# Another order of the attention stage's operations, and other PSUM banks for them, in a three-layer decoder kernel

**Profiler page.** One profiled execution on the slowest core, in us unless ns is written; L12 is line 12 of the kernel. 1 busy time (PEld: TensorE's weight loads), 2 busy tenths in 40 slices (PEclk: granted clock), 3 DMA queues, 4 the chain that ended last, 5 costly groups with the idle time before them and its releaser, 6 DMA issues.

```text
span 1622.8 us, 27855 instructions
## 1 busy us (share of the span) xinstructions
PE 1466.0 (90%) x10404; PEld 898.9 (55%) x10404; DVE 1195.7 (74%) x2027; ACT 900.8 (56%) x1448; POOL 770.9 (48%) x693
## 2 busy tenths in 40 slices
PE   6889898988789888587999999999999999999984
PEld 2357666676544444243665566556646664666454
DVE  3669697889569999877776667667766776667657
ACT  3448676767543544455556555655555565556542
POOL 3427272823221324887465446544744474456412
PEclk8889898979699999788999999999999999999997
DMA  9510010003101110210100010001100010001002
GB/s 287 191 53 3 29 53 29 27 28 105 53 31 48 53 53 2 77 53 13 40 27 26 27 40 27 26 27 35 32 26 27 27 40 27 27 27 37 4 1 104
DMA packets 68165, 74.72 MB, mean 46 GB/s; under 512 B 9013, under 2 KB 46517, under 8 KB 67009
## 3 DMA queue, kind: packets, MB, share of 16 engines
q1 hardware_dynamic: 67456, 68.73, 13.1%
q10 hardware_dynamic: 576, 4.19, 0.7%
HBM read 49.66 MB, written 10.49 MB: 37 GB/s over the span
## 4 chain that ended last, share of the span: by engine, by line
PE 65%; DVE 16%; issue 10%; ACT 4%; POOL 4%; SPq 1%; DVEq 0%; DMA 0%; ACTq 0%; POOLq 0%
PE banks L1169 49%; PE banks L914 8%; DVE nmf L1548 3%; PE banks L968 2%; PE banks L1023 1%; PE banks L1007 1%; PE banks L985 1%; DVE wk L1668 1%; DVE top L1672 1%; DVE plo L1562 1%; ACT pf L1261 1%; DVE attf L1679 1%; POOL mid L891 1%; POOL xsum L818 1%; PE banks L1116 1%
## 5 line engine op out<-in xcount | busy, mean ns | idle before, releaser
L1169 PE MATMUL banks<-xc,w 128*128 128x512 f16 x2688 | 588.8, 381 | 17.1 <-ACT banks L1212 17.1
L1169 PEld LDWEIGHTS banks<-xc,w 128*128 128x128 f16 x2688 | 263.6, 98 | 336.8 <-ACT banks L1212 23.2
L1169 PE MATMUL banks<-wd,mid 128*128 128x256 f16 x2688 | 296.5, 273 | 3.4 <-POOL mid L891 2.0
L1169 PEld LDWEIGHTS banks<-wd,mid 128*128 128x128 f16 x2688 | 262.8, 98 | 38.0 <-issue 2.5
L891 POOL TENSOR_TENSOR mid<-m,mid 128x512 f16<-128x512 f32 x64 | 74.6, 1165 | 315.5 <-ACT mid L1212 315.4
L1212 ACT ACTIVATE banks<-banks 128x512 f32<-128x512 f32 x192 | 108.3, 578 | 186.6 <-PE banks L1169 186.6
L891 POOL TENSOR_TENSOR mid<-msum,mid 128x512 f16<-128x512 f32 x128 | 186.0, 1472 | 0.0
L789 POOL TENSOR_TENSOR plo<-pf,phi 128x1280 f16<-128x1280 f32 x24 | 63.8, 2658 | 182.0 <-ACT phi L1212 182.0
L1493 DVE SCALAR_TENSOR_TENSOR w<-stage,w 128x512 f16<-128x512 f32 (+1 forms) x56 | 63.0, 1164 | 103.6 <-ACT w L1212 103.6
L1212 ACT ACTIVATE mid<-msum 128x512 f16<-128x512 f32 x128 | 81.1, 633 | 86.2 <-DVE msum L1855 30.0
L1548 DVE TENSOR_REDUCE nmf<-banks 128x1 f32<-128x512 f32 (+3 forms) x256 | 106.9, 481 | 4.7 <-PE banks L987 4.2
(11 more groups left out here) (252 smaller groups left out, 2940.1 us busy)
## 6 DMA issues: line engine op xcount, KB each, us to landing
stage<-w_fold SPq DMA_DIRECT2D x24, 256.0 KB, 3.0
stage<-in_Wg SPq DMA_DIRECT2D x24, 256.0 KB, 3.1
stage<-in_Wu SPq DMA_DIRECT2D x24, 256.0 KB, 3.1
stage<-in_Wd SPq DMA_DIRECT2D x24, 256.0 KB, 2.8
vcat<-vnext SPq DMA_DIRECT2D x8, 528.0 KB, 5.2
x_in<-in_x SPq DMA_DIRECT2D x4, 1024.0 KB, 6.9
x_res<-in_x SPq DMA_DIRECT2D x4, 1024.0 KB, 6.1
c_raw<-in_ctx SPq DMA_DIRECT2D x4, 1024.0 KB, 5.6
```

Of the source, the lines that this page charges most:

```text
L1169: mm = nc.tensor.matmul(out, l(x, i), r(y, i), start=start and i == 0 and j == 0, stop=stop and i == k - 1 and j == 2, skip_group_check=True)
```

**Old kernel.**

- time, median of 3 runs: 1623.98 us (1619.18 to 1624.6)
- profiled execution: 1624.6 us, span 1622.8 us
- PE busy: 1466.0 us (90%)
- DVE busy: 1195.7 us (74%)
- ACT busy: 900.8 us (56%)
- POOL busy: 770.9 us (48%)
- granted TensorE clock, mean: 0.941

**Reference program.**

```python
def attn(x, Wq, Wkv_down, Wk_up, Wv_up):            # x: (4, 512, 512)
    q = (x @ Wq).reshape(B, S, 16, 32).transpose(0, 2, 1, 3)
    c_kv = x @ Wkv_down                              # (4, 512, 128)
    k = (c_kv @ Wk_up).reshape(B, S, 16, 32).transpose(0, 2, 1, 3)
    v = (c_kv @ Wv_up).reshape(B, S, 16, 32).transpose(0, 2, 1, 3)
    # rotary position embedding on the last 24 of the 32 columns of q and k
    ...
    scores = where(causal, -inf, einsum('bhqd,bhkd->bhqk', qf, kf) * scale)
    out = einsum('bhqk,bhkd->bhqd', softmax(scores), v)
    return out.transpose(0, 2, 1, 3).reshape(B, S, E)

x = layernorm(x + attn(x, Wq, Wkv_down, Wk_up, Wv_up))
x = layernorm(x + cross_attention(x, ...))
x = layernorm(x + experts(x, ...))
```

**Modification.** The lists of the four engines in the loop of stage A are put into another order, and the steps that share banks 6 and 7 are dealt to them in another way. The set of steps is the same. On PE a body now begins with `xT.0 xT.1 bk.0` in place of `k1.0 bk.0`; `ln.0` stands in the middle of ACT's and DVE's lists instead of near their ends; POOL's `lo.5` comes after `rope.5`. The lists for the start stay, but their steps take the new banks. The last hunk names the first step that is not in the start's list, `q0.0`.

```diff
--- before.py
+++ after.py
@@ -66,16 +66,16 @@
 A_KIND = {"mTn": "mT"}
 A_PER = {"xT": DT, "c": 1, "row": 2 * TT, "v": TT, "q0": TT, "k0": TT, "q1": TT, "k1": TT, "mT": H // G, "pv": H}
 A_BANK = {"xT": (6, 7, 6, 7),
-          "q1": (6, 7, 6, 7),
-          "k1": (7, 6, 7, 6),
-          "row": (6, 7, 6, 6, 6, 7, 6, 6),
-          "c": (7,),
-          "pv": (7, 6, 7, 7, 7, 7, 7, 6, 6, 7, 6, 7, 6, 6, 7, 6),
-          "mT": (None, 7, 6, 6),
-          "v": (7, 6, 7, 7),
-          "q0": (6, 6, 7, 6),
-          "k0": (7, 7, 6, 7),
-          "mTn": (7,)}
+          "q1": (6, 6, 7, 6),
+          "k1": (7, 7, 7, 6),
+          "row": (6, 7, 7, 7, 6, 7, 6, 7),
+          "c": (6,),
+          "pv": (7, 7, 7, 7, 6, 6, 7, 6, 6, 6, 7, 7, 7, 7, 7, 7),
+          "mT": (None, 6, 7, 7),
+          "v": (6, 6, 6, 6),
+          "q0": (6, 6, 7, 7),
+          "k0": (7, 6, 7, 6),
+          "mTn": (6,)}
 
 
 def steps(text):
@@ -84,24 +84,28 @@
 
 
 A_PE = steps("""
-    k1.0 bk.0 q1.0 q1.1 bq.5 xT.0 xT.1 bk.1 xT.2 xT.3 bq.6 k1.1 k1.2 bk.2 q1.2 c.0 row.0 row.1 bq.7 q1.3 k1.3 bk.3 pv.0 row.2
-    mT.1 bq.8 pv.1 v.0 bk.4 bq.9 row.3 pv.2 bq.10 v.1 pv.3 bk.5 v.2 row.4 bq.11 pv.4 bk.6 row.5 mT.2 bq.12 bk.7 k0.0 row.6
-    pv.5 row.7 bq.13 bk.8 q0.0 pv.6 pv.7 bk.9 q0.1 k0.1 bq.14 k0.2 bq.15 q0.2 q0.3 bk.10 k0.3 pv.8 bk.11 mT.3 pv.9 bqn.0 bk.12
-    bqn.1 pv.10 bqn.2 pv.11 bk.13 v.3 bqn.3 bk.14 pv.12 mTn.0 bqn.4 bk.15 pv.13 pv.14 pv.15
+    xT.0 xT.1 bk.0 bq.5 q1.0 k1.0 xT.2 xT.3 bk.1 q1.1 bq.6 k1.1 row.0 q1.2 bk.2 k1.2 c.0 pv.0 bq.7
+    q1.3 row.1 bk.3 k1.3 row.2 mT.1 bq.8 pv.1 v.0 row.3 bk.4 bq.9 pv.2 row.4 bq.10 v.1 pv.3 bq.11 bk.5 v.2
+    row.5 bq.12 row.6 bk.6 mT.2 pv.4 bq.13 row.7 bk.7 q0.0 bq.14 k0.0 pv.5 bk.8 q0.1 pv.6 k0.1 bk.9
+    q0.2 bq.15 pv.7 k0.2 bk.10 pv.8 q0.3 k0.3 bk.11 mT.3 pv.9 bqn.0 bk.12 pv.10 bqn.1 bk.13 pv.11 bk.14
+    pv.12 bqn.2 bk.15 pv.13 bqn.3 v.3 pv.14 mTn.0 bqn.4 pv.15
 """)
 A_ACT = steps("""
-    k1.0 exp.0 hi.0 xT.0 xT.1 xT.2 xT.3 exp.1 k1.1 k1.2 hi.1 c.0 exp.2 row.0 row.1 k1.3 exp.3 pv.0 hi.2 row.2 rhi.0 v.0 pv.1
-    exp.4 row.3 rhi.1 pv.2 rhi.2 hi.4 v.1 pv.3 exp.5 hi.5 v.2 rhi.3 row.4 pv.4 exp.6 row.5 hi.6 rhi.4 k0.0 row.6 exp.7 row.7
-    rhi.5 pv.5 exp.8 hi.8 rhi.6 pv.6 pv.7 exp.9 k0.1 k0.2 rhi.7 hi.9 exp.10 k0.3 pv.8 hi.10 exp.11 pv.9 ln.0 pv.10 exp.12
-    hi.12 pv.11 exp.13 hi.13 v.3 exp.14 hi.14 pv.12 exp.15 pv.13 pv.14 pv.15
+    xT.0 xT.1 exp.0 k1.0 xT.2 xT.3 exp.1 hi.0 k1.1 hi.1 row.0 k1.2 exp.2 c.0 pv.0 hi.2 row.1 k1.3 rhi.0 exp.3 row.2 rhi.1 pv.1
+    row.3 v.0 exp.4 rhi.2 hi.4 pv.2 row.4 rhi.3 v.1 ln.0 pv.3 v.2 row.5 exp.5 rhi.4 hi.5 row.6 rhi.5 exp.6 pv.4
+    hi.6 row.7 exp.7 rhi.6 k0.0 pv.5 exp.8 pv.6 k0.1 hi.8 rhi.7 exp.9 pv.7 k0.2 hi.9 exp.10 pv.8 hi.10 k0.3 exp.11 pv.9
+    exp.12 pv.10 hi.12 exp.13 pv.11 hi.13 exp.14 pv.12 hi.14 exp.15 pv.13 v.3 pv.14 pv.15
 """)
 A_DVE = steps("""
-    q1.0 q1.1 max.5 xT.0 xT.1 xT.2 xT.3 max.6 lo.0 q1.2 c.0 res.0 q1.3 max.7 res.1 mT.1 max.8 v.0 max.9 res.2 rlo.0 max.10
-    rlo.1 v.1 lo.4 rlo.2 v.2 max.11 mT.2 max.12 rlo.3 lo.6 res.3 max.13 q0.0 rlo.4 comb.0 rlo.5 rlo.6 q0.1 max.14 lo.8 q0.2
-    rlo.7 q0.3 max.15 mT.3 maxn.0 maxn.1 comb.1 maxn.2 lo.12 comb.2 maxn.3 v.3 mTn.0 lo.14 maxn.4 ln.0 comb.3
+    xT.0 xT.1 q1.0 max.5 xT.2 xT.3 q1.1 res.0 lo.0 q1.2 max.6 res.1 c.0 q1.3
+    max.7 res.2 mT.1 rlo.0 max.8 rlo.1 v.0 max.9 rlo.2 res.3 max.10 v.1 lo.4 rlo.3 max.11 v.2
+    ln.0 max.12 rlo.4 mT.2 max.13 lo.6 q0.0 rlo.5 max.14 q0.1 comb.0 q0.2 max.15
+    lo.8 rlo.6 rlo.7 q0.3 mT.3 maxn.0 comb.1 lo.12 maxn.1 comb.2 maxn.2
+    lo.14 maxn.3 v.3 mTn.0 maxn.4 comb.3
 """)
 A_POOL = steps("""
-    lo.1 rope.0 rope.1 lo.2 rope.2 rope.3 lo.5 rope.4 rope.5 rope.6 rope.7 lo.9 lo.10 lo.13
+    rope.0 lo.1 rope.1 lo.2 rope.2 rope.3 rope.4 rope.5 lo.5 rope.6 rope.7 lo.9
+    lo.10 lo.13
 """)
 
 
@@ -1053,7 +1057,7 @@
                 else:
                     at = A_FIRST_PE.index(u)
                     heads(A_FIRST_PE, None, 0, [], at, at + 1)
-            at = A_FIRST_PE.index(next(u for u in A_FIRST_PE if u not in A_START_PE))
+            at = A_FIRST_PE.index(("q0", 0))
             pe.wait_ge(lora_added, 24)
             heads(A_FIRST_PE, None, 0, [], at)
             for k in ("xT", "c", "row", "v", "q0", "k0"):
```

**Outcome.** The edit cost 0.7% of the run time.

The changed kernel takes 1635.92 us (median of 20 runs, 1630.18 to 1642.14), the kernel before 1625.2 us (20 runs, 1618.53 to 1630.84): ratio 1.007, 95% interval 1.0056 to 1.0084, so about 11 us slower. The profiled executions have spans of 1638.6 and 1622.8 us, 15.8 us apart, more than the medians: the profiled execution of the changed kernel took 1640.47 us, near the upper end of its runs, so its trace shows more of a loss than the median does.

What follows compares the result with a forecast made beforehand. The prediction took PE's work to set each attention body. Waits of 1 to 1.5 us a body, with four batches' heads about 5 us, gave 1629 us, 8 times in 10 between 1616 and 1643; slower by over 0.3% had 0.49.

Steps and rivals of the forecast that it cites:

- PE's work sets a body, and only its gaps and the clock can be won or lost: Attention loop: PE busy 82 to 84 of about 91 us a body; open are 7 to 9 us of gaps and the clock.
- 1 to 1.5 us a body comes through, times four: Attention stage, four batches: most added waiting hides under PE's work; 1 to 1.5 us a body shows, about 5 us in all.
- The named waits: Middle of a body: particular scores, low halves and exponentials now stand behind other steps; part of the 1 to 1.5 us.
- `lo.8` behind `max.15`: Middle of a body: exponential 10 waits for this low half, which comes 1.48 us later on the chain of exponentials.
- `exp.6` behind `rhi.5`: Middle of a body: exponential 6 now stands behind this step; no size of its own.
- `lo.5` behind a rope: Middle of a body: this low half now stands behind a further rope; no size of its own.
- scores 5 and on stand behind more of PE's steps: Middle of a body: scores 4 to 6 each stand behind one or two more projections; no size of its own.
- the banks cost the start next to nothing: Start of the stage: the projections' banks, with `row.0` and `c.0` both in bank 6, cost next to nothing.
- The tail sheds its table loads, 2 us a body: Tail of two or three bodies: two ACT table loads of 1.28 us each vanish, saving 2 us a body.
- The forecast's rival sum: Tail sheds table loads, PE's clock stays up, 2 us a body saved: 1617 us; chance of over 0.3% faster 0.22.

**Why the direction was right and the place and the size were not.**

**What the change cost, and where.** The new lists and banks of the attention stage make the kernel 10.7 us slower (1635.92 against 1625.2 us), and the cause is the last batch, which has no next batch to prepare: there the new order leaves the engines waiting for one another, and PE idle enough for its clock to fall. With the last batch's lists and banks put back, under the new bodies, the time is 1.0018 times that of before (0.9998 to 1.0037). With nothing but the last batch's lists new, it is 1.0101 times (1.0069 to 1.0133). In the profiled executions the last batch takes 70.6 us from first to last exponential instead of 55.7, and its first exponential starts 0.3 us apart. The traced execution of the changed kernel is a slow one of its runs (1640.47 us), so the 15 us overstate the usual loss.

**"PE's work sets a body, and only its gaps and the clock can be won or lost": borne out in the loop.** The bodies took 85, 91 and 90 us before and 87, 93 and 87 after, from first exponential to first exponential. In sum PE was idle for 6.3 us more and busy for 5.5 us less, at clocks of 0.97, 0.92 and 0.94 in place of 0.94, 0.91 and 0.90: what the order lost in gaps came back through the clock. The first exponential of the last batch lay between 358.8 and 363.0 us in all the kernels traced, new bodies or old.

**"1 to 1.5 us a body comes through, times four": this is the step that failed.** A delay that mostly hides under PE's own work was taken as the same in all four batches. In the loop little or nothing comes through: exponential 5 of batch 1 is 8.4 us late, with the table loads and later scores ahead of it, but PE has the next batch's projections and transposes meanwhile, and by exponential 15 all is caught up. A loop's share of zero isn't shown: with the last batch put back, the interval reaches 1.0037, or 6 us; but with nothing but the last batch's lists new the interval begins at 1.0069, which leaves next to nothing of the change's 1.007 for the loop. In the last batch those fillers are gone, waits for a score, a bank or a maximum end in an exponential, and the sum of the term is 15 us in the profile and 10.7 us in the medians, not 5. It should have been read from the last batch's own stretch, where PE was busy for 47 of 57 us and ACT for 44: no engine had work enough to hide the order's waits. That 1629 us came out on the right side, and its range held the result, is in part luck: 5 us were spread over four batches, and some 11 fell on one.

**What the 15 us consist of.** Old order with new banks in the last batch: 63.2 us. New order with old banks: 68.5. Both new: 70.6. Both old, under the new bodies: 59.6. So in these four executions the order is worth 7 to 9 us, and the banks 2 to 4 us. The times bear out the order (with the old banks 1.0018 to 1.0101, intervals apart; with the new ones 1.0043 to 1.007, intervals that overlap a little). That the new banks cost anything they do not show, as with the new order the old banks gave 1.0101 and the new ones 1.007. Nor is a difference of 3 us between two traces safe: two kernels that kept nearly all of the new order (only the layernorm moved back in one, only one product of values moved and given another bank in the other) began the last batch at 359.7 and 359.8 us, had equal first five steps of 29.8 us, and ended it at 427.0 and 427.8 us, where the traced changed kernel took 27.5 us for these steps and ended at 433.1. The last 3.9 us, between 59.6 and 55.7, are for the most part (3.3 us) a collision of DVE with POOL that the profiled execution of before escaped by 0.05 us: a scaling on DVE took 2.33 us in place of 0.17, and the next scores waited behind it. In places: exponentials 0 to 5 lose 5.0 us, 5 to 8 lose 5.9, 8 to 11 lose 1.4, 11 to 15 lose 2.7. With PE idle for 17 us instead of 10, its clock averages 0.73 instead of 0.86, and the same products take 7.6 us longer; one product of values that exponential 13 waits for took 4.42 us in place of 2.40. The Trainium skill, TensorE: Matmul & The Clock Gate, section HAM oscillation, describes a kernel whose waits between bursts of products let the clock drop back to the low level, so that the next burst starts slow. The trace agrees: full clock up to 393 us, 0.23 us of work in the next 4 us, then 0.50.

**Which single step carries it: open, and perhaps no fair question.** With the layernorm moved back to the tail the ratio was 1.0063, with one product of values moved ahead 1.0085, with four scores moved ahead of their maxima 1.0082; the change itself has 1.007. In the last of these the wait went elsewhere: the score of head 7 no longer waited, and that of head 8 did, for the same late maximum. With PE's list and banks old and the other engines' lists new, the kernel was slowest of all (1.0113, 1.0077 to 1.0149). PE's list new against the others old is untried. With the old banks it can't run: by the lists, PE's `q1.3` would wait in bank 7 for ACT's copy of `pv.0`, which ACT has behind `k1.3`, which PE has behind `q1.3`.

**The named waits.** That `lo.8` behind `max.15` would delay exponential 10 was wrong: in the last batch its step is 3.01 us, against 3.57 before. `exp.6` behind `rhi.5` and `lo.5` behind a rope can't touch the last batch, which has neither rotation nor `rhi`. That scores 5 and on stand behind more of PE's steps was right: `bk.7` behind `bq.13` turned a late maximum into 5.46 us of waiting for exponential 7. That the banks cost the start next to nothing is in keeping with the traces: the first exponential came 0.6 us sooner with the new ones, but it lay anywhere from 90.2 to 96.0 us in the eight kernels traced with that same start, so the 0.6 us says nothing by itself.

**"The tail sheds its table loads, 2 us a body": right in size, wrong in worth.** From exponential 11 to 12 the step fell from 5.77 to 2.78 us in batch 1 and from 5.46 to 3.42 in the last. But the loads were paid ahead of exponential 5, and moving them back in the last batch made no difference that the runs could show. The forecast's rival sum was off too: two or three bodies at 2 us are 4 to 6 us, which gives 1618 to 1620 us from 1624 and not 1617, unless the clock gives back the rest. PE's clock did rise in the loop, as that rival had it, but fell in the last batch.

**What to carry to other kernels.**

A list that is in balance inside a pipelined loop need not be so in the last pass, where the filler of the next pass is missing: give the epilogue a list and a bank table of its own, and forecast its time from its own stretch of the trace. Lists of several engines, and the table of banks they share, are one object: here, undoing one engine's part or one step moved the wait or made things worse. Where a small instruction of DVE and a long one of POOL start within a microsecond of each other, expect two outcomes, and don't take one profile for the kernel.

**What the runs showed of the hardware that was not expected.**

DVE's scalings were held up by a subtraction that POOL had begun. A scaling of 16 elements a partition took 2.33 us in place of 0.17, from 387.69 us to 390.02, where POOL's 2.61 us ended at 389.99. Of the layernorm's four row scalings (1.92 us together undisturbed), which took 4.21 us, POOL's low half began as the first one ran (392.55 us) and ended at 395.20. In the other order, where DVE's were nearly through, POOL's subtraction took 2.96 us instead of 2.61. The Trainium skill, SBUF — State Buffer, section Who interferes with whom, says that DVE in its two-port modes and GpSimd (POOL) contend for one shared pair of ports, and that whoever issues first holds it for the whole instruction while the other is blocked. The long hold-ups agree with it; which mode DVE was in, no row shows. Steps with such a hold-up were 3 to 5 us longer than steps without it (5.84 against 2.51 us, 8.01 against 3.32), since PE's next scores hung on it. The profiled executions fell on either side by start times that lay 0.05 to 1.4 us apart. That this is what spreads the changed kernel's runs over 1630 to 1642 us is a guess, as only one execution of it was traced.
